# Row maxima of six attentions, spread by ScalarE into four zero-padded copies and subtracted with one wide product a bank, under a new order of the work

**Trace summary.** How to read it: one execution, slowest core, us unless ns; L and a number is a source line. 1 busy time by engine, 2 the same in 40 slices (tenths; PEclk the granted TensorE clock), 3 DMA queues, 4 the chain that set the end, 5 groups by cost and what they waited for, 6 DMA issues and landing times.

```text
span 5003.5 us, 174487 instructions
## 1 busy us (share of the span) xinstructions
PE 4366.4 (87%) x65164; PEld 3546.7 (71%) x65164; DVE 3556.1 (71%) x10486; ACT 1865.3 (37%) x3782; POOL 675.4 (13%) x1681
## 2 busy tenths in 40 slices
PE   1689989898998989999898999989899898999986
PEld 1477777777777777777777777777777777777775
DVE  1367777777777777777777777777777777777773
ACT  0134333333344334334333333434334433433431
POOL 0111111111111111111111111111111111111110
PEclk7699999999999999999999999999999999999996
DMA  2000000000000000000000000000000000000000
GB/s 66 3 5 4 9 4 3 10 3 9 3 8 5 3 10 3 10 3 5 8 3 10 3 10 4 3 10 3 9 3 8 5 3 10 3 10 3 4 3 3
DMA packets 65779, 35.21 MB, mean 7 GB/s; under 512 B 35640, under 2 KB 63760, under 8 KB 64912
## 3 DMA queue, kind: packets, MB, share of 16 engines
q1 hardware_dynamic: 64912, 23.29, 2.2%
HBM read 19.07 MB, written 4.19 MB: 5 GB/s over the span
## 4 chain that ended last, share of the span: by engine, by line
issue 77%; POOL 12%; PE 6%; DVE 2%; POOLq 1%; SPq 1%; ACT 1%; PEldq 0%; DMA 0%; DVEq 0%; ACTq 0%
POOL rstd L1078 7%; POOL var L1076 3%; POOL probs L1065 2%; PE pair L738 1%; PE pair L778 1%; PE pair L871 1%; PE pair L811 1%; SPq L568 1%; POOL after_wait L1063 0%; SPq L571 0%; POOLq L1077 0%; ACT probs L982 0%; PE pair L847 0%; PE pair L907 0%; PE pair L691 0%
## 5 line engine op out<-in xcount | busy, mean ns | idle before, releaser
L1266 DVE TENSOR_REDUCE nmax<-pair 128x8 f32<-128x616 f32 (+1 forms) x768 | 687.1, 936 | 300.5 <-PE pair L738 282.6
L982 ACT ACTIVATE probs<-pair 77x1024 f32<-77x1024 f32 (+1 forms) x640 | 619.3, 1020 | 302.4 <-PE pair L788 301.6
L738 PE MATMUL pair<-kT,qT 32*128 32x77 f32 (+2 forms) x9728 | 466.4, 323 | 115.6 <-ACT probs L982 73.8
L1076 POOL TENSOR_TENSOR var<-mv,eps_cols 128x1 f32<-128x1 f32 x512 | 97.0, 190 | 3157.0 <-DVE mv L1320 3157.0
L738 PEld LDWEIGHTS pair<-kT,qT 32*128 32x128 f32 x9728 | 316.9, 191 | 239.1 <-issue 232.8
L778 PE MATMUL pair<-qT,kT 32*77 32x128 f32 (+1 forms) x10240 | 383.6, 288 | 53.2 <-DVE x L1311 44.4
L966 ACT ACTIVATE nmT<-pair 128x128 fp32r<-128x128 f32 x384 | 105.7, 275 | 812.5 <-PE pair L746 811.7
L778 PEld LDWEIGHTS pair<-qT,kT 32*77 32x77 f32 (+1 forms) x10240 | 312.5, 167 | 126.4 <-issue 97.6
L1078 POOL TENSOR_TENSOR rstd<-var,minus_half 128x1 f32<-128x1 f32 x704 | 387.7, 551 | 55.2
L811 PE MATMUL pair<-probs,v 77*32 77x128 f32 (+1 forms) x6144 | 348.6, 289 | 35.0 <-ACT probs L982 27.6
L1311 DVE TENSOR_TENSOR x<-pair,x 128x128 f32<-128x128 f32 x576 | 165.2, 287 | 295.4 <-PE pair L871 295.3
(11 more groups left out here) (190 smaller groups left out, 8994.5 us busy)
## 6 DMA issues: line engine op xcount, KB each, us to landing
x_in<-in_x SPq DMA_DIRECT2D x64, 64.0 KB
out<-y SPq DMA_DIRECT2D x64, 64.0 KB, 1.6
c_in<-in_ctx SPq DMA_DIRECT2D x64, 38.5 KB
mask_in<-in_mask_Bx1xSxS_ff SPq DMA_DIRECT2D x64, 38.5 KB
keys_in<-in_mask_Bx1x1xS_if SPq DMA_DIRECT2D x64, 38.5 KB
key_in<-in_mask_Bx1x1xS_if SPq DMA_DIRECT2D x64, 0.3 KB
W<-in_L_xattn_w_qkv SPq DMA_DIRECT2D x1, 768.0 KB
Wo<-in_L_xattn_Wo SPq DMA_DIRECT2D x1, 512.0 KB
```

Of the source, the lines that this page charges most:

```text
L738: mm = pe.matmul(dst, qT, kT, start=not bs and s == 0, stop=s == halves - 1, skip_group_check=True)
L982: act.activation(t.probs[0:nk, 1024 * u:1024 * u + 1024], both_banks(c, name)[0:nk, :], ACT.Exp, bias=t.key_bias[0:nk, :] if a == 0 else 0 ...
L1076: pool.tensor_tensor(of_norm(t.var, n), src, small[eps], ALU.add).then_inc(eps_added[c], 1)
L1266: dve.tensor_reduce(t.nmax[:, 8 * u:8 * u + 8].rearrange("p (j h) -> p j h", j=2), src, AX.X, ALU.max, negate=True).then_inc(score_read[c], 1)
```

**Starting point.**

| | before |
|---|---|
| median of 3 runs | 4993.22 us (4990.73 to 4996.95) |
| profiled execution, its own time | 5005.25 us |
| its span | 5003.5 us |
| PE busy | 4366.4 us (87%), 65164 matmuls |
| PE weight loads busy | 3546.7 us (71%) |
| DVE busy | 3556.1 us (71%) |
| ACT busy | 1865.3 us (37%), 3782 instructions |
| POOL busy | 675.4 us (13%) |

**Task.**

```python
# layer 0 (cross-attention); the others have the same form
scores = jnp.einsum('bqhd,bkhd->bhqk', q, k)
scores = jnp.where(mask == 0, jnp.float32(-1e+20), scores)
attn = jax.nn.softmax(scores / jnp.sqrt(jnp.float32(EMBED)), axis=-1)   # takes off each row's maximum
out = jnp.einsum('bhqk,bkhd->bqhd', attn, v).reshape(B, S, E)
# then an output product, a norm, an MLP and a norm; L1 and L3 hold two attentions each, L2 one
```

**Change tried.** Before, ScalarE made one copy of the turned maxima, and sixteen products of 128 columns each picked one slot by their weights. Now ScalarE makes four copies, each scaled per partition by a column of zeros and ones, so that copy p keeps only the rows of slot p. The four copies stand side by side, and one product of 512 columns with weights of ones does for a bank what four did. Weights of ones take the place of the picking columns. All starting times of the plan are new, and with them the order of the steps on every engine and the banks; some durations that it was made with are new too.

```diff
 START = {
-    ("nm", 0): dict(DVE=56.48, PE=57.03, ACT=58.49), ("ST", 0): dict(PE=61.51, ACT=62.37),
-    ("S", 1): dict(PE=91.15, DVE=93.67), ("nm", 1): dict(DVE=96.34, PE=97.18, ACT=98.06),
-    ("ST", 1): dict(PE=99.36, ACT=101.18, POOL=103.79), ("PV", 1): dict(PE=111.39, DVE=113.92),
-    ("nm", 2): dict(DVE=131.91, PE=132.88, ACT=137.80), ("ST", 2): dict(PE=138.23, ACT=139.09),
-    ("nm", 4): dict(DVE=247.38, PE=249.03, ACT=249.91), ("ST", 4): dict(PE=251.35, ACT=253.40),
...
+    ("nm", 0): dict(DVE=28.08, PE=29.15, ACT=30.32), ("ST", 0): dict(PE=33.13, ACT=34.28),
+    ("S", 1): dict(PE=68.14, DVE=70.41), ("nm", 1): dict(DVE=73.15, PE=73.81, ACT=74.21),
+    ("ST", 1): dict(PE=75.62, ACT=77.31, POOL=81.21), ("PV", 1): dict(PE=85.62, DVE=90.65),
+    ("nm", 2): dict(DVE=109.32, PE=109.88, ACT=110.21), ("ST", 2): dict(PE=111.77, ACT=112.67),
+    ("nm", 4): dict(DVE=205.57, PE=206.12, ACT=206.73), ("ST", 4): dict(PE=208.14, ACT=209.28),
...
 TAKES = {
-    ("nm", 0): dict(DVE=0.40, PE=0.18, ACT=0.28), ("ST", 0): dict(PE=0.71, ACT=2.20),
-    ("ST", 1): dict(PE=0.71, ACT=2.05, POOL=4.40),
...
+    ("nm", 0): dict(DVE=0.40, PE=0.18, ACT=1.11), ("ST", 0): dict(PE=0.47, ACT=2.20),
+    ("ST", 1): dict(PE=0.47, ACT=2.05, POOL=2.60),
...
-            t.nmT = sb(f"nmT{c}", [128, 128], F32R)
+            t.nmT = sb(f"nmT{c}", [128, 4, 128], F32R)
...
             def less_maxima(c, a):
                 t, nk = cs[c], ATT[a]["nk"]
                 pe.wait_ge(nmT_ready[c], now.nth("nmT_ready", a))
-                for p in range(4):
-                    for j in range(4):
-                        r = slice(32 * j, 32 * j + 32)
-                        name = f"sT{a}_{j // 2}"
-                        mm = pe.matmul(bank(c, name, j % 2)[0:nk, 128 * p:128 * p + 128],
-                                       pick_r[r, p:p + 1].broadcast_to([32, nk]), t.nmT[r, :],
-                                       start=False, stop=True, skip_group_check=True)
-                        if p == 3:
-                            mm.then_inc(filled(c, name, j % 2), 1)
+                for j in range(4):
+                    r = slice(32 * j, 32 * j + 32)
+                    name = f"sT{a}_{j // 2}"
+                    pe.matmul(bank(c, name, j % 2)[0:nk, :].rearrange("k (h q) -> k h q", h=4),
+                              one_r[r, :].broadcast_to([32, nk]), t.nmT[r, :, :], start=False, stop=True,
+                              skip_group_check=True).then_inc(filled(c, name, j % 2), 1)
...
                 elif st[0] == "nm":
-                    evacuate(c, f"nm{st[1]}", t.nmT[:, :], bank(c, f"nm{st[1]}")[:, 0:128], nmT_ready)
+                    name = f"nm{st[1]}"
+                    wait_filled(act, now, c, name)
+                    for p in range(3):
+                        act.activation(t.nmT[:, p, :], bank(c, name)[:, 0:128], ACT.Identity, scale=picks[:, p:p + 1])
+                    act.activation(t.nmT[:, 3, :], bank(c, name)[:, 0:128], ACT.Identity,
+                                   scale=picks[:, 3:4]).then_inc(nmT_ready[c], 1)
...
-            step(dve.tensor_copy(pick_r[:, :], picks[:, 0:4]))
+            step(dve.tensor_copy(one_r[:, :], ones1[:, :]))
```

More of the change, by code:

```diff
@@ L56 @@
-    ("out", 1): dict(PE=116.51, DVE=117.15), ("kv", 2): dict(PE=114.58, DVE=121.17, ACT=115.85),
-    ("stats", 4): dict(DVE=117.69, POOL=119.04), ("apply", 4): dict(DVE=120.61, PE=121.65, ACT=122.00),
-    ("q", 2): dict(PE=122.63, DVE=123.22), ("S", 2): dict(PE=124.66, DVE=127.41),
-    ("nm", 2): dict(DVE=131.91, PE=132.88, ACT=137.80), ("ST", 2): dict(PE=138.23, ACT=139.09),
-    ("PV", 2): dict(PE=143.55, DVE=145.96), ("out", 2): dict(PE=147.75, DVE=148.33),
-    ("kv", 3): dict(PE=155.93, DVE=160.70, ACT=160.25), ("stats", 5): dict(DVE=151.55, POOL=152.90),
@@ L62 @@
[L62 to L71, removed]
-    ("nm", 4): dict(DVE=247.38, PE=249.03, ACT=249.91), ("ST", 4): dict(PE=251.35, ACT=253.40),
-    ("PV", 4): dict(PE=256.09, DVE=258.65), ("out", 4): dict(PE=262.95, DVE=264.11),
@@ L74 @@
[L74 to L79, removed]
@@ L80 @@
-    ("down", 3): dict(PE=309.60, DVE=312.63), ("stats", 10): dict(DVE=313.46, POOL=320.83),
-    ("apply", 10): dict(DVE=321.88), ("QK", 0): dict(PE=58.04), ("QK", 1): dict(PE=98.59), ("QK", 2): dict(PE=135.18),
-    ("QK", 3): dict(PE=187.64), ("QK", 4): dict(PE=246.70), ("QK", 5): dict(PE=285.51),
+    ("inputs",): dict(DVE=20.93, PE=16.09, ACT=16.56), ("kv", 0): dict(PE=20.61, DVE=21.44, ACT=21.37),
+    ("q", 0): dict(PE=20.31, ACT=20.75), ("S", 0): dict(PE=22.64, DVE=26.15),
+    ("stats", 0): dict(ACT=24.72, POOL=27.92), ("mask",): dict(DVE=21.43),
@@ new lines @@
+    ("nm", 0): dict(DVE=28.08, PE=29.15, ACT=30.32), ("apply", 0): dict(DVE=29.01, PE=41.19, ACT=41.90),
+    ("ST", 0): dict(PE=33.13, ACT=34.28), ("PV", 0): dict(PE=37.35, DVE=39.59), ("out", 0): dict(PE=42.15, DVE=43.08),
+    ("stats", 1): dict(DVE=43.39, POOL=44.10), ("apply", 1): dict(DVE=45.15, PE=46.57, ACT=47.18),
+    ("up", 0): dict(PE=47.74, ACT=49.19), ("down", 0): dict(PE=51.05, DVE=53.80),
+    ("stats", 2): dict(DVE=54.25, POOL=55.13), ("apply", 2): dict(DVE=56.19),
+    ("stats", 3): dict(DVE=56.73, POOL=57.45), ("apply", 3): dict(DVE=60.62, PE=61.72, ACT=62.05),
@@ new lines @@
+    ("q", 1): dict(PE=65.02, DVE=66.27), ("kv", 1): dict(PE=64.14, DVE=66.17, ACT=67.49),
+    ("S", 1): dict(PE=68.14, DVE=70.41), ("nm", 1): dict(DVE=73.15, PE=73.81, ACT=74.21),
+    ("ST", 1): dict(PE=75.62, ACT=77.31, POOL=81.21), ("PV", 1): dict(PE=85.62, DVE=90.65),
+    ("out", 1): dict(PE=92.33, DVE=92.91), ("kv", 2): dict(PE=103.14, DVE=104.15, ACT=106.53),
+    ("stats", 4): dict(DVE=93.21, POOL=93.91), ("apply", 4): dict(DVE=95.34, PE=95.98, ACT=96.45),
+    ("q", 2): dict(PE=101.49, DVE=104.07), ("S", 2): dict(PE=106.49, DVE=107.36),
@@ new lines @@
+    ("nm", 2): dict(DVE=109.32, PE=109.88, ACT=110.21), ("ST", 2): dict(PE=111.77, ACT=112.67),
+    ("PV", 2): dict(PE=116.06, DVE=118.34), ("out", 2): dict(PE=119.85, DVE=120.54),
+    ("kv", 3): dict(PE=121.42, DVE=124.83, ACT=123.38), ("stats", 5): dict(DVE=121.00, POOL=121.70),
+    ("apply", 5): dict(DVE=123.55, PE=124.57, ACT=125.64), ("up", 1): dict(PE=126.36, ACT=128.44),
+    ("down", 1): dict(PE=132.85, DVE=134.12), ("stats", 6): dict(ACT=136.15, POOL=137.75),
+    ("apply", 6): dict(DVE=140.08, PE=140.51, ACT=141.75), ("q", 3): dict(PE=142.39, DVE=145.61),
@@ new lines @@
+    ("S", 3): dict(PE=149.69, DVE=153.79), ("nm", 3): dict(DVE=156.06, PE=156.79, ACT=158.74),
+    ("ST", 3): dict(PE=161.91, ACT=162.57), ("PV", 3): dict(PE=165.28, DVE=169.42),
+    ("oT", 3): dict(PE=171.52, ACT=172.68), ("out", 3): dict(PE=174.34, DVE=176.57),
+    ("stats", 7): dict(ACT=177.69, POOL=178.34), ("apply", 7): dict(DVE=179.39, PE=180.97, ACT=181.59),
+    ("up", 2): dict(PE=182.30, ACT=185.86, DVE=189.65), ("down", 2): dict(PE=190.50, DVE=191.77),
+    ("copyT",): dict(PE=192.68, ACT=193.01), ("q", 4): dict(PE=194.58, DVE=196.94),
@@ new lines @@
+    ("kv", 4): dict(PE=194.76, DVE=197.94, ACT=200.81), ("S", 4): dict(PE=200.69, DVE=201.90),
+    ("nm", 4): dict(DVE=205.57, PE=206.12, ACT=206.73), ("ST", 4): dict(PE=208.14, ACT=209.28),
+    ("PV", 4): dict(PE=215.97, DVE=219.22), ("out", 4): dict(PE=222.55, DVE=226.21),
+    ("kv", 5): dict(PE=239.76, DVE=242.79, ACT=241.78), ("stats", 8): dict(DVE=233.87, POOL=237.84),
+    ("apply", 8): dict(DVE=240.84, PE=247.28, ACT=248.17), ("q", 5): dict(PE=249.49, DVE=250.88),
+    ("S", 5): dict(PE=253.65, DVE=256.20), ("nm", 5): dict(DVE=258.43, PE=259.13, ACT=260.30),
@@ new lines @@
+    ("ST", 5): dict(PE=262.72, ACT=265.62), ("PV", 5): dict(PE=267.90, DVE=270.11),
+    ("out", 5): dict(PE=273.50, DVE=274.96), ("stats", 9): dict(DVE=278.76, POOL=281.72),
+    ("apply", 9): dict(DVE=283.23, PE=285.11, ACT=286.71), ("up", 3): dict(PE=287.30, ACT=290.53),
+    ("down", 3): dict(PE=295.09, DVE=296.47), ("stats", 10): dict(DVE=296.94, POOL=297.84),
+    ("apply", 10): dict(DVE=299.19), ("QK", 0): dict(PE=31.77), ("QK", 1): dict(PE=73.98), ("QK", 2): dict(PE=110.83),
+    ("QK", 3): dict(PE=157.41), ("QK", 4): dict(PE=204.81), ("QK", 5): dict(PE=256.62),
@@ L87 @@
     ("q", 0): dict(PE=0.29, ACT=0.28), ("S", 0): dict(PE=1.44, DVE=1.90), ("stats", 0): dict(ACT=0.50, POOL=0.90),
-    ("mask",): dict(DVE=0.50), ("nm", 0): dict(DVE=0.40, PE=0.18, ACT=0.28),
-    ("apply", 0): dict(DVE=0.20, PE=0.18, ACT=0.42), ("ST", 0): dict(PE=0.71, ACT=2.20),
+    ("mask",): dict(DVE=0.50), ("nm", 0): dict(DVE=0.40, PE=0.18, ACT=1.11),
+    ("apply", 0): dict(DVE=0.20, PE=0.18, ACT=0.42), ("ST", 0): dict(PE=0.47, ACT=2.20),
     ("PV", 0): dict(PE=2.08, DVE=1.35), ("out", 0): dict(PE=0.42, DVE=0.30), ("stats", 1): dict(DVE=0.55, POOL=0.90),
@@ L94 @@
     ("q", 1): dict(PE=0.29, DVE=1.10), ("kv", 1): dict(PE=0.56, DVE=1.70, ACT=0.40),
-    ("S", 1): dict(PE=2.08, DVE=2.50), ("nm", 1): dict(DVE=0.40, PE=0.18, ACT=0.28),
```

(19 more changed lines are left out.)

**After the run.** The kernel now needs 3.1% more time.

| | before | after |
|---|---|---|
| median of 4 runs | 4991.98 us | 5156.74 us (5106.76 to 5176.78) |
| ratio, 95% interval | 1 | 1.0314 [1.0282, 1.0346] |
| span of the profiled execution | 5003.5 us | 5104.0 us |
| PE's mean granted clock over that span | 0.954 | 0.947 |

The changed kernel's four runs spread over 70 us, and the slower ones were granted a lower clock: 5106.76 us at a mean of 0.947, 5140.68 at 0.939, and 5172.80 and 5176.78 at 0.924 and 0.930.

What follows compares the result with a forecast made beforehand. The prediction took TensorE as nearly the bound, busy 278.23 of 306 us in the steady stretch. From 4993 us it took 60 saved by the wide products and added 20 for waits: about 4953 us, range 4840 to 5055.

Steps and rivals of the forecast that it cites:

- TensorE is nearly the bound, and its waits are set by the order: Steady stretch: TensorE's matmuls busy 278.23 of 306 us; its 27.8 us of waiting set by the order of work.
- The wide products save 0.07 to 0.26 us a stage, about 60 us: Softmax stages: four 512-column products replace sixteen narrow ones, saving 27 to 100 us over 384 stages, about 60.
- The 0.3 us that the prediction gave as the least: Softmax stage: low end of the estimated 0.3 to 0.49 us for the four wide products together.
- Three more copies of 0.28 us bring the maxima 0.84 us later: ScalarE in each softmax stage: three added copies, 323 us in all; maxima reach TensorE 0.84 us later.
- 20 us for waits on the later maxima: TensorE before the wide products: 20 us charged in all for waits, since there is little slack.
- the 1.8 to 2.0 us that the new plan leaves between transpose and products in three attentions: Three of six attentions: the plan leaves only this time for about 1.6 us of work between transpose and products.
- The alternative that the prediction named: TensorE waits 0.4 us more in each of 384 stages, 154 us against 60 saved: about 5087 us; slower had chance 0.36.

**Why the prediction was wrong: the copies were late, and the order made TensorE wait and slow down.**

The prediction was 4953 us with a range of 4840 to 5055, and faster the likeliest; the kernel takes 5156.74 us.

**The main cause is double.** The four copies by ScalarE bring the maxima late, and the new order makes TensorE wait more and work at the lower clock more often. In the old order the new products with four copies took 5063.79 us, and 4950.95 with one copy, which takes off the mean of four heads' maxima instead of each head's. So the copies cost 113 us and the products give back 42: some 70 us net. The new order with the old products and one copy took 5093.32 us, 98 more than before. The sum, about 167 us, accounts for the 162 to 165 measured, within the spread of the runs (50 us in the one, 70 in the changed kernel).

Step by step (a stage is the softmax of one attention of one sample, 384 in all; a turn is four samples, 16 in all):

- *TensorE is nearly the bound, and its waits are set by the order.* This held. It is also why the order could not be left out of the sum as neutral.
- *The wide products save 0.07 to 0.26 us a stage, about 60 us.* The mechanism was right; the size lies at the low end. In the old order four 512-column products take 0.48 us (74.6 + 40.1 us for 239 stages), where sixteen narrow ones took 0.558: 0.078 us a stage, 30 us. The 0.3 us that the prediction gave as the least stood on no row. With one copy the whole kernel gained 42.
- *Three more copies of 0.28 us bring the maxima 0.84 us later.* This held: the four take 1.14 us from first start to last end, 0.86 more than the one. A copy scaled by a column takes 368 ns (median), not the 278 of a copy without one, but the copies overlap (three in 0.88 us). The Trainium skill, "ScalarE: Activation LUTs", section "What ACT_TABLE_LOAD costs", states that each pointer operand of one value a partition adds about 93 ns to an activation; the trace agrees, with 90.
- *20 us for waits on the later maxima.* This is the step that failed first. TensorE runs its instructions in order, and the copy before ended 0.12 us ahead of the products. With four copies TensorE waited for them, or for the bank that they are made from, 74.9 us in 3000 in the old order, against 7.5 before: over sixteen turns 108 us more. In the new order it waited 49.3 us, against 14.7 with one copy: 55 us more. All of the 49.3 falls on one stage a sample, which waits 1.23 us. It is the fifth attention. The prediction took the 1.8 to 2.0 us that the new plan leaves between transpose and products in three attentions for room, but in this one no step of TensorE's order lies in these 2.02 us (the scores with keys on partitions are planned at 204.81, the transpose at 206.12, the products at 208.14), and the planned times set only the order, not when an engine starts. The alternative that the prediction named, waits of 0.4 us in each stage against the saving, was thus the right mechanism for one half, though the waits were 0.28 us a stage in the old order and 0.14 in the new; slower had a chance of 0.36.
- *The new order as such was given no price.* This is the second failure, 98 us. Two things in it cost time. First, ScalarE's functions, which can be read off the order of their starting times: the old order runs a Silu and two Gelus side by side, three table loads a sample; the new one has six, three of them ahead of exponentials. With Relu in place of Gelu and Silu, the order's cost falls from 98 to 67 us, and that of the whole change from 162 to 84. Second, waits that have nothing to do with tables: without any loads and with one copy, TensorE still waits 61.5 us for a normed tile of VectorE and 59.8 for keys, in 3000 us, where the old order's largest wait without loads is 38.5.
- *The clock was not in the sum.* Of what the order costs without loads, idle time is a third; the rest is the same matmuls running longer, at a granted clock of 0.96 for 0.99. Of the 3000 us from 1000 to 4000, taken in pieces of 2 us, 258 us have a granted clock under 0.75 in this order without loads, and 86 in the old one. In 39 of the 46 places where the clock fell in the new order, TensorE had just waited for keys.

How a late probability can be followed by slow matmuls is seen in the changed kernel. Timeline, 2176 to 2194 us:

```profile
2177.67 1.28 ACT L981 ACT_TABLE_LOAD   x1 [0.17 <-PE pair L789]
...
2178.96 1.93 ACT L981 ACTIVATE probs<-pair 77x1024 f32<-77x1024 f32 x2
...
2181.21 6.83 PE L846 MATMUL pair<-v,probs 77*128 77x130 f32 x32 [0.87 <-ACT probs L981]
```

The windows of the same stretch (length, then busy us of PE, PEld, DVE, ACT, POOL; the granted clock is the third number from the end):

```profile
2180.00:2182.00 2.00, 1.13 (x14) 0.79 (x7) 1.77 (x4) 1.18 (x3) 1.26 (x4) 0.93 0.00 0
2182.00:2184.00 2.00, 2.00 (x11) 2.00 (x11) 0.57 (x3) 0.00 (x0) 0.08 (x1) 0.50 0.00 0
```

The scores are there at 2177.6, the Exp load stands in front of the exponentials, TensorE works lightly and then waits 0.87 us, and as its 32 products of probabilities and values begin the clock falls to 0.50, that is 1.2 GHz. They take 6.83 us. For another sample, 152 us earlier, the same 32 products ran after the same wait of 0.87 us from 2028.73 for 3.84 us. From 1000 to 4000 us this wait comes 39 times (0.86 to 0.93 us); 26 times the products behind it take 3.84 us, and 13 times 6.8 to 7.3. So the wait does not always bring the clock down, but where it does, about 3 us follow 0.87. Without loads this wait is gone. These 13 are the smaller part of the 57 places where the changed kernel's clock falls: at 39 others TensorE waits for a normed tile of VectorE, its largest wait (72.9 us in 3000, 2.1 at the longest).

What stays open: whether the new order would have been level with the old one had the two Gelus and the Silu stood side by side, and the keys and the normed tile been made earlier; that the waits bring the clock down is read from the order of events, no run took them out alone.

**What to carry to other kernels.**

Where an engine runs in order and another must hand it an operand, price the hand-over before the saving: a cheaper product loses if its operand comes 1 us later and no other work lies between (here 0.12 us of slack stood in the trace). Count the steps between the two in the engine's order; a gap in planned times is none. When a plan is replaced, read ScalarE's functions off it in order, and look for table loads that stand between a product and the one that needs the result; loads whose delay TensorE does not wait for did no harm here, though they delayed the Gelus. Read the granted clock behind each idle stretch of TensorE: the slower matmuls after it can cost more than its own length.

**What the runs showed of the hardware.**

- Table loads are 1.283 us each, and cost between nothing and much by their place: three more a sample ahead of the Gelus, whose results TensorE did not wait for, left the kernel 27 us faster, while two Exp loads a sample between scores and probabilities, with the two Gelu loads that they need, one of which came behind the scores as well, made it 624 us slower. The Trainium skill, "ScalarE: Activation LUTs", section "What ACT_TABLE_LOAD costs", adds a drain of about 1.38 us to each load; in the changed kernel a load starts 0.03 us after the end of the activation before it (2009.54 + 1.94, then 2011.51), the next activation starts within 0.02 us of a load's end (2177.67 + 1.28, then 2178.96), and the measurement decides.
- The lower clock can cost more than the waits that go before it: 27.8 of the 40.2 us a turn that the late loads added were busy time of TensorE, at a granted clock of 0.88 for 0.98. It is not so with every wait: in the old order the wide products with four copies left TensorE 6.2 us a turn more of idle time than with one copy (34.7 for 28.5), and the clock was 0.98 with both. Runs of the changed kernel differ by 70 us with the clock they were granted, from 0.924 to 0.947.
- Four products of 512 columns, 32 rows deep, on four row groups take 0.46 to 0.51 us together, about what one lasts (454 to 493 ns).
